# Gathering the expert blocks by token number instead of scattering tokens by place, in a fused graph-transformer layer

**Profile.** One profiled execution on the slowest core, in us unless ns is written; L12 is line 12 of the kernel. 1 busy time (PEld: TensorE's weight loads), 2 busy tenths in 40 slices (PEclk: granted clock), 3 DMA queues, 4 the chain that ended last, 5 costly groups with the idle time before them and its releaser, 6 DMA issues.

```text
span 1168.8 us, 13944 instructions
## 1 busy us (share of the span) xinstructions
PE 1017.0 (87%) x4912; PEld 739.4 (63%) x4912; DVE 768.0 (66%) x1356; ACT 377.7 (32%) x382; POOL 189.6 (16%) x132
## 2 busy tenths in 40 slices
PE   2969999999999998999999999998999895619772
PEld 2725646468888766876776676666666663617651
DVE  7377787862266576237788878877777539534667
ACT  2210101111212204111555555555546741503320
POOL 4320000002100420040050000000011103085113
PEclk9989999998999998999999999999999997559887
DMA  6100000001000013785702021020200220344330
GB/s 220 72 36 1 1 1 1 0 1 37 36 1 1 1 73 133 208 245 146 283 27 68 1 69 48 21 68 1 68 33 5 88 108 0 154 152 147 130 102 33
DMA packets 28765, 82.29 MB, mean 70 GB/s; under 512 B 5497, under 2 KB 5513, under 8 KB 26404
## 3 DMA queue, kind: packets, MB, share of 16 engines
q1 hardware_dynamic: 25748, 73.80, 19.9%
q0 software_dynamic: 2960, 7.71, 1.7%
HBM read 51.80 MB, written 31.59 MB: 71 GB/s over the span
## 4 chain that ended last, share of the span: by engine, by line
PE 69%; DVE 17%; ACT 6%; issue 4%; DMA 2%; POOL 1%; DVEq 0%; SPq 0%; POOLq 0%; ACTq 0%
PE W L759 9%; PE N L689 9%; PE W L700 7%; PE W L916 7%; PE W L818 6%; DVE piece_max L1576 4%; PE N L775 4%; PE W L896 3%; DVE pr_l L1659 3%; PE W L895 3%; PE N L864 2%; ACT pr L1181 2%; ACT pr_h L1183 2%; PE N L1033 2%; PE W L689 2%
## 5 line engine op out<-in xcount | busy, mean ns | idle before, releaser
L1576 DVE TENSOR_REDUCE piece_max<-N 128x1 f32<-128x512 f32 (+2 forms) x240 | 134.2, 588 | 40.2 <-PE N L865 39.1
L1659 DVE TENSOR_TENSOR pr_l<-pr,pr_h 128x1250 fp32r<-128x1250 f32 x80 | 118.5, 1481 | 38.6 <-ACT pr_h L1183 38.3
L1181 ACT ACTIVATE pr<-W 128x1250 f32<-128x1250 f32 x80 | 97.3, 1216 | 139.9 <-PE W L896 139.9
L1412 DVE TENSOR_SCALAR hot_src<-iota,edge_t 125x1280 bf16<-125x1280 f16 x177 | 101.0, 570 | 36.4 <-PE W L759 19.2
L759 PE MATMUL W<-hot_src,hot_dst 125*128 125x512 bf16 x531 | 112.0, 353 | 8.6 <-DVE hot_dst L1414 8.6
L1183 ACT ACTIVATE pr_h<-pr 128x1250 fp32r<-128x1250 f32 x80 | 99.9, 1249 | 2.5
L759 PEld LDWEIGHTS W<-hot_src,hot_dst 125*128 125x128 bf16 x531 | 40.3, 99 | 76.8 <-DVE hot_dst L1414 51.0
L597 POOL CAST w_h<-stage 128x2048 fp32r<-128x2048 f32 x8 | 15.4, 1925 | 332.7 <-PE N L689 227.7
L818 PE MATMUL W<-act_h,big 128*128 128x512 f32 (+3 forms) x240 | 64.5, 355 | 1.0 <-DVE big L1288 0.9
L864 PE MATMUL N<-big 128*128 128x512 f32 (+1 forms) x150 | 56.6, 377 | 9.5 <-DVE piece_max L1576 9.0
L916 PE MATMUL W<-pr_l,val_h 128*96 128x512 f32 (+2 forms) x240 | 61.5, 365 | 0.3
(11 more groups left out here) (342 smaller groups left out, 2293.2 us busy)
## 6 DMA issues: line engine op xcount, KB each, us to landing
stage<-in_w_all SPq DMA_DIRECT2D x10, 1024.0 KB, 4.8
qk_dram<-big SPq DMA_DIRECT2D x32, 320.0 KB, 4.4
expert_raw<-in_w_experts SPq DMA_DIRECT2D x8, 1024.0 KB, 5.8
big<-qk_dram SPq DMA_DIRECT2D x20, 320.0 KB, 7.8
tok_dram<-fill SPq DMA_DIRECT2D x17, 258.0 KB, 3.7
tok<-tok_dram SPq DMA_DIRECT2D x17, 258.0 KB, 3.9
res_dram<-fill SPq DMA_DIRECT2D x17, 256.0 KB, 3.7
acc<-res_dram SPq DMA_DIRECT2D x17, 256.0 KB, 4.2
```

What stands on the lines that cost most here:

```text
L1181: act.activation(pr[0:r, i % 2, 0:N], o_[0:r, 0:N], ACT.Exp).then_inc(drained["W0"], 1)
L1412: dve.tensor_scalar(hot_src[0:CE, b, 0:NP], iota16[0:CE, :], edge_t[:, 0, bass.ds(c + b, 1)], None, ALU.is_equal)
L1576: dve.tensor_reduce(piece_max[0:r, t, c:c + 1], o_[0:r, 0:min(c1, N) - c0], AX.X, ALU.max) \
L1659: dve.tensor_tensor(pr_l[0:r, i % 2, 0:N], pr[0:r, i % 2, 0:N], pr_h[0:r, i % 2, 0:N].bitcast(F32), ALU.subtract).then_inc(s_plo, 1)
```

**Starting point.**

| | before |
|---|---|
| median time, us | 1166.1 (1165.71 to 1166.35, 3 runs) |
| profiled execution: its own time, us | 1170.55 |
| profiled execution: span, us | 1168.8 |
| mean granted TensorE clock | 0.936 |
| TensorE busy | 1017.0 us (87%) |
| VectorE busy | 768.0 us (66%) |
| ScalarE busy | 377.7 us (32%) |
| GpSimd busy | 189.6 us (16%) |
| TensorE busy from 1014 to 1048 us | 1.15 of 34 us, clock 0.50 |

**Task.**

```python
xn = layernorm(x)                                        # x: 1250 tokens x 512, f32
x = x + sage_conv(xn, src, dst) + linear_attention_block(xn)
y = layernorm(x)
q, k, v = y @ Wq + bq, y @ Wk + bk, y @ Wv + bv          # 8 heads of 64
ctx = softmax(q k^T / 8) v                               # per head, 1250 x 1250
x1 = layernorm(y + ctx @ Wo + bo) * g1 + beta1
idx = argmax(x1 @ Wg + bg)                               # one of 8 experts for each token
h = gelu(x1 @ W1[idx] + b1[idx])                         # 512 -> 256
moe = h @ W2[idx] + b2[idx]                              # 256 -> 512
out = x + layernorm(x1 + moe) * g2 + beta2
```

**Change tried.** Tokens are stored to DRAM in token order, each tile as soon as it is normalised. The router works out for each row of each block which token belongs there: one-hot rows and columns are multiplied on TensorE, and VectorE turns the result into token numbers. GpSimd gathers blocks of tokens and residuals with them, 34 indirect loads, in place of 20 indirect stores and SyncE's 34 plain loads. The residual with its offset is made during the third head of attention through a two-tile buffer, in place of filling the places. The expert offsets of the blocks are packed in three words. GpSimd takes the low part of expert 3 as well, so VectorE has four experts, one of them ahead of the router. The projections of all ten tiles have banks of their own and are released tile by tile. The roots of the blocks' variances are taken by Newton steps on VectorE, without ScalarE, in six groups instead of five. Placements and semaphores are left out below.

```diff
...
 NE, HID = 8, 256
 UNITS = NH * T
 NB = (N + NE * (P - 1)) // P
-ROW = D + 4
+ROOT_SEED = 1597463007.0
 NO_TOKEN = 1 << 20
 EXPERT = 2 * KC * D
...
         EARLY, MIDDLE, LATE = [4], [5, 7, 3], [0, 1, 2, 6]
-        BY_POOL = [4, 5, 7]
-        BY_DVE = [3] + LATE
+        BY_POOL = EARLY + MIDDLE
...
                 load_stack(h)
                 if h == 2:
-                    sp.wait_ge(s_fillset, 2)
-                    for b in range(NB):
...
+                    sp.wait_ge(s_rawclear, 1)
                     for half in range(2):
...
                         sp.dma_start(bias_raw[half * NE:half * NE + 1, HID + D:], ffn_rows[1:2, :]).then_inc(s_braw, 16)
+                    for t in range(T + 1):
+                        if t < T:
+                            if t >= 2:
+                                sp.wait_ge(s_resout[t % 2], 16 * (t // 2))
+                            sp.dma_start(res_stage[0:rows(t), t % 2, :], x1_dram[cols(t), :]).then_inc(s_resin[t % 2], 16)
+                        if t:
+                            v = t - 1
+                            sp.wait_ge(s_resadd, t)
+                            sp.dma_start(res_dram[cols(v), :], res_stage[0:rows(v), v % 2, :]).then_inc(s_resout[v % 2], 16)
             def load_expert(e):
                 sp.dma_start(expert_raw[e][:, :], w_experts[e]).then_inc(s_raw[e], 16)
...
                 if e == 3:
                     sp.wait_ge(s_ctx, NH)
...
                 load_expert(e)
-            def load_block(n, part):
-                b = n % T
...
+            for t in range(T):
+                sp.wait_ge(s_tok, t + 1)
+                sp.dma_start(tok_dram[cols(t), :], tok[0:rows(t), t, :]).then_inc(s_tst, 16)
             for b in range(T):
-                sp.wait_ge(s_out[b], 16 * (2 if b + T < NB else 1))
+                sp.wait_ge(s_rb[b], 16 * (4 if b + T < NB else 2))
...
-            def fill_and_biases():
+            def biases_and_residuals():
                 wait_drained(pool, ("v", T - 1))
                 wait_filled(pool, ("v", T - 1))
-                pool.memset(fill[:, 0:D], 0.0).then_inc(s_fillset, 1)
-                pool.memset(fill[:, D:ROW].bitcast(I32), NO_TOKEN).then_inc(s_fillset, 1)
-                pool.memset(bias_raw[:, :], 0.0).then_inc(s_fillset, 1)
+                pool.memset(bias_raw[:, :], 0.0).then_inc(s_rawclear, 1)
                 pool.wait_ge(s_braw, 96)
...
                     pool.tensor_scalar(raw, raw, half_no[:, 0:1], None, ALU.mult).then_inc(s_bias, 1)
                     pool.wait_ge(s_bias, 4 * i + 3)
                     pool.tensor_tensor(part[:, :], raw, part[:, :].bitcast(F32), ALU.add).then_inc(s_bias, 1)
+                for t in range(T):
+                    r = rows(t)
+                    pool.wait_ge(s_resin[t % 2], 16 * (t // 2 + 1))
+                    pool.tensor_tensor(res_stage[0:r, t % 2, :], res_stage[0:r, t % 2, :], row_c[0:r, 5, :], ALU.add) \
+                        .then_inc(s_resadd, 1)
+                    pool.wait_ge(s_resadd, t + 1)
             for u in range(W_O + 1):
                 pool.wait_ge(s_stage, 16 * (u + 1))
...
                 if u == W_O:
                     pool.wait_ge(s_ctx, 6)
                     pool.wait_ge(s_bias, 12)
-                    pool.wait_ge(s_filled_dram, 32 * NB)
+                    for i in range(2):
+                        pool.wait_ge(s_resout[i], 16 * (T // 2))
...
-            pool.wait_ge(s_ids, 1)
-            pool.wait_ge(s_slot, 1)
...
+            def token_gather(n):
                 b = n % T
-                pool.wait_ge(s_tb[b], 16 * (n // T + 1))
+                if n >= T:
+                    pool.wait_ge(s_fin, n - T + 1)
+                pool.indirect_dma_start(out=tok[:, b, :], out_offset=None, in_=tok_dram[:, :],
+                                        in_offset=bass.IndirectOffsetOnAxis(ap=token_i[:, n:n + 1], axis=0),
+                                        bounds_check=N - 1).then_inc(s_tb[b], 16)
+            def residual_gather(n):
+                b = n % T
+                if n >= T:
+                    pool.wait_ge(s_rb[b], 32)
+                pool.indirect_dma_start(out=acc[:, b, :], out_offset=None, in_=res_dram[:, :],
+                                        in_offset=bass.IndirectOffsetOnAxis(ap=token_i[:, n:n + 1], axis=0),
+                                        bounds_check=N - 1).then_inc(s_rb[b], 16)
+            def block_out(n):
+                b = n % T
                 pool.wait_ge(s_fin, n + 1)
                 pool.indirect_dma_start(out=out[:, :],
-                                        out_offset=bass.IndirectOffsetOnAxis(ap=tok[:, b, D:D + 1].bitcast(U32), axis=0),
+                                        out_offset=bass.IndirectOffsetOnAxis(ap=target_i[:, n:n + 1], axis=0),
                                         in_=acc[:, b, :], in_offset=None, bounds_check=N - 1, oob_is_err=False) \
-                    .then_inc(s_out[b], 16)
+                    .then_inc(s_rb[b], 16)
+            pool.wait_ge(s_tst, 16 * T)
+            pool.wait_ge(s_u, T)
+            pool.wait_ge(s_tokid, 2)
+            for n in range(T):
+                token_gather(n)
+                if n:
+                    residual_gather(n - 1)
+            residual_gather(T - 1)
+            for n in range(NB):
+                block_out(n)
+                if 1 <= n <= NB - T:
+                    residual_gather(n + T - 1)
+                if n < NB - T:
+                    token_gather(n + T)
...
-                    end(last, ("sa3", t // 3))
-            for t in range(6, T):
-                end(project(begin(("sa", t)), t, range(KC)), ("sa", t))
+            for t in range(T):
+                if t in (6, 7):
+                    begin(("sa", t))
+                if t >= 8:
+                    pe.wait_ge(s_summed, t - 7)
+                project(sa_bank[t], t, [KC - 1] if t < 6 else range(KC)).then_inc(s_sa, 1)
...
             pe.wait_ge(s_route, 6)
-            pe.wait_ge(s_rconst, 8)
...
             last.then_inc(s_rank, 1)
-            for w in ("W0", "W1", "N0", "N1"):
-                pe.wait_ge(drained[w], used[w])
+            pe.wait_ge(s_tokt, T)
+            pe.wait_ge(s_hotrow, 1)
+            for t in range(T):
+                last = pe.matmul(token_bank[:, 0:2 * NB], row_hot[:, t, :], block_cols[:, t, :, :], start=t == 0,
+                                 stop=t == T - 1)
+            last.then_inc(s_inverse, 1)
             pe.wait_ge(s_expert, 1)
-            where = [pe.value_load(expert_i[0:1, n:n + 1], min_val=0, max_val=(NE - 1) * EXPERT) for n in range(NB)]
+            words = [pe.value_load(word_i[0:1, i:i + 1], min_val=0, max_val=8 ** 7 - 1) for i in range(3)]
+            where = [((words[n // 7] >> (3 * (n % 7))) & (NE - 1)) * EXPERT for n in range(NB)]
...
                 last.then_inc(s_xt, 1)
             def up(n):
+                where[n] = pe.snap(where[n])
                 pe.wait_ge(s_xtl, n + 1)
...
             pe.wait_ge(s_sel, 1)
             pe.wait_ge(s_elp, len(BY_POOL))
-            pe.wait_ge(s_el, len(BY_DVE))
+            pe.wait_ge(s_el, len(LATE))
             up(0)
...
-                act.sem_inc(s_tokt, 1)
+                               tokt_bank[t % 3].rearrange("p (k c) -> p k c", k=KC)[:, :, 0:r], ACT.Copy).then_inc(s_tokt, 1)
             for t in range(4):
                 u_of(t)
+            expert_hi(MIDDLE[0])
+            expert_hi(MIDDLE[1])
             context_hi(NH - 1)
             for t in range(4, T):
                 u_of(t)
-            sqrt_of_variance(0, 4)
-            expert_hi(5)
...
+            sqrt_of_variance(*TOKEN_GROUPS[0])
+            expert_hi(MIDDLE[2])
+            for t in range(T):
                 token_columns(t)
-            for e in LATE:
-                expert_hi(e)
+                if t == 2:
+                    sqrt_of_variance(*TOKEN_GROUPS[1])
+                if t == 4:
+                    sqrt_of_variance(*TOKEN_GROUPS[2])
+                if t in (3, 4, 6, 9):
+                    expert_hi(LATE[(3, 4, 6, 9).index(t)])
             act.wait_ge(s_blockis, 1)
...
-            def block_roots(g):
-                t0, t1 = GROUPS[g]
...
+            def minus_two_roots(var, out_ap, work):
+                step(dve.reciprocal(out_ap, out_ap))
+                step(dve.tensor_tensor(work, out_ap, out_ap, ALU.mult))
+                step(dve.tensor_tensor(work, work, var, ALU.mult))
+                step(dve.scalar_tensor_tensor(out_ap, work, -3.0, out_ap, ALU.add, ALU.mult))
+            def scaled_roots(t0, t1):
+                v, r, w = var2[:, t0:t1], rs2[:, t0:t1], root_w[:, t0:t1]
+                step(dve.tensor_scalar(v, mv2[:, t0:t1, 1], LN_EPS, None, ALU.add))
+                step(dve.tensor_scalar(r.bitcast(I32), v.bitcast(I32), -0.5, ROOT_SEED, ALU.mult, ALU.add))
+                for c in (-3.0, -12.0, -768.0):
+                    if t1 - t0 == 1:
```

(124 more changed lines are left out.)

153 lines of the change are left out of this document (57 added, 96 removed).

**Effect.** New time over old: 0.9728, so faster.

| | before | after |
|---|---|---|
| median time, us | 1166.2 (1165.7 to 1166.8, 4 runs) | 1134.3 (1132.0 to 1137.7, 4 runs) |
| profiled execution: its own time, us | 1170.55 | 1133.89 |
| profiled execution: span, us | 1168.8 | 1132.1 |
| mean granted TensorE clock | 0.936 | 0.952 |

The ratio after to before is 0.9728, 95% interval 0.9703 to 0.9754: 2.7% faster, or 31.9 us by the medians. The before execution that was profiled stands 4.4 us above its median, so the two traces differ by 36.7 us.

A forecast was written before the change was run, and what follows sets the result against it. The prediction took a chain across engines, with TensorE idling, to bound the program's end. From 1166 us it took 13, 9 and 22 and added 2, giving 1124; a slightly higher clock made it 1123 us, range 1106 to 1141.

The forecast's parts named there:

- The bound: End of the program: a chain across engines bounds it, and TensorE idles, working 1.15 us of 34 before the first up product.
- From the logits to the first up product: Behind the router: taking token stores off the path makes 31 us about 12, with 5.5 added; about 13 us saved.
- Ahead of the router: Before the logits: earlier expert splits, tiles released one by one and projections out of TensorE's way gain 8 to 10 us.
- In the blocks: TensorE's two 15.6 us stretches between transposes of period 4.6: earlier scaling and reloading without waiting remove both, 22 us.
- a reload that does not wait for the output: In the blocks: credited together with scaling two blocks earlier for removing both waits, 22 us for the two changes.
- Newton steps: Block roots: VectorE pays about 2.6 us a group against 1.0, ScalarE loses eight 1.28 us table loads; 2 us loss.
- The clock: Granted clock: may rise a little with the shorter idle stretch, taking the forecast from 1124 to 1123 us.
- The way to slower: Residual loop's ten trips, at 9 us each alone, hold SyncE 92 us, next head's load due at 65; 1172 us, slower 0.03.

**Why the prediction was right in direction and 11 us too low.**

The prediction was 1123 us, within 1106 to 1141; the changed kernel took 1134.3 us.

The main cause of the gain is that the blocks are scaled sooner, by Newton steps on VectorE instead of square roots on ScalarE two iterations later. That ends TensorE's two waits for a reused slot of the ten in which blocks are held. Made alone in the kernel before, it took the time from 1166.0 to 1149.6 us; taken back alone out of the changed kernel, it raised 1134.3 to 1148.4 us. Both edits change two things together, where the roots are taken and when the blocks are scaled. The trace of before speaks for the second: ScalarE's roots of the first four blocks were ready at 1080.5 us and VectorE took them up at 1086.8, having been given other work first, and the up products kept their period of 4.61 us while ScalarE loaded its tables at 1079.0 and 1081.6 us (1.28 us each). ScalarE's roots with an earlier scaling were not tried. With the scatters put back alone in place of the gathers, the changed kernel took 1142.2 us, 7.9 more (11.5 by the traces); the rest came ahead of the router.

- **The bound.** The prediction said that a chain across engines sets the end and TensorE idles in it. It holds: the span fell by 36.7 us between the two traces, and TensorE's busy time by 4.2 of them.
- **From the logits to the first up product: 31 us behind the indices fall to 12, and 5.5 are added ahead of them, about 13 us.** Right in size, and so was its reason. The traces show 31.3 to 13.6 us behind the indices and 5.3 us more ahead of them, 12.4 us net. One detail was off: it had VectorE's subtractions hold the second gather, as they had held the second scatter, and they held the first, because they began 0.5 us ahead of it (1013.59 and 1014.06 us). That they hold it was tested: with two of the three moved ahead of the router, the gather's instruction fell from 7.38 to 2.97 us and the time to 1127.9 us. The Trainium skill, "SBUF — State Buffer", section "SBUF: two separate sides", says that a DMA issued by GpSimd waits for its descriptors while VectorE runs an operation in a two-port mode, since that locks GpSimd out of the port pair that the two share. These runs agree in kind, but the page's section "Who interferes with whom" infers that VectorE's two-input tensor_tensor leaves descriptor writing free, and here such operations, 6.67 and 2.27 us of them, held an indirect DMA's instruction until they ended; the measurement decides.
- **Ahead of the router: 8 to 10 us.** Right in size: 2.1 us to the first sum and 8.0 us from there to the logits. The reasons named were the splits of two experts moved ahead into the last head, and the projected tiles released one by one. Each undone alone costs: with the splits moved back the kernel took 1138.5 us, 4.2 more (8.5 us by the traces), and with tiles released in threes and two late banks shared again 1141.7 us, 7.3 more. Together that is more than was gained; that either lets the other's wait come last would explain it, but the two were not undone together.
- **In the blocks: 15.6 us between two transposes less their period of 4.6, twice, 22 us.** This is the step that failed, by size; that the waits were there and that scaling sooner would end them was right. The 15.6 us lay between two rows of the chain of waits, and that chain had left TensorE in between: a block's transposes at 1084.96 us are not on it. TensorE's own timeline has gaps of 11.67 and 11.25 us between up products with a period of 4.61, 13.7 us lost, and 3.7 us more right behind them, where the granted clock was 0.68 and 0.65 for 6 us each. So 17.4 us could be had and not 22. The prediction also credited a reload that does not wait for the output. It is worth nothing that shows: with ScalarE's roots put back the gather still came 5.87 us late, and with Newton roots alone in the kernel before, where the reload waits, the blocks took 75.1 us as in the changed kernel (75.2).
- **Newton steps: 2 us of loss.** This term was too small: they cost TensorE 3.5 us in three gaps, so the blocks gained 14.1 us net (89.3 to 75.2) where 20 were forecast. The stretch from the last up product to the last output is 25.1 us before and 24.9 after, so they neither cost nor gain at the end.
- **The clock.** It rose, as the prediction said it might, but as a result: in the blocks the granted clock was 0.89 from 1050 to 1140 us before and 0.96 from 1026 to 1102 us after. What it gave is inside the 17.4 us: the slow stretches behind the two waits went with the waits. In the idle stretch ahead of the blocks it was 0.50, the 1.2 GHz level, in both.
- **The way to slower.** The prediction feared that the loop of residual loads, adds and stores in the third head would hold SyncE past the next head's load. Its last store was issued by 615.5 us, and that load at 626.5 us.

So the traces give 12.4 us from the logits to the first up product, 10.1 ahead of the logits and 14.1 in the blocks, which from 1166.2 is 1129.6 us. Of the other 4.7 us to 1134.3, 4.4 are the amount by which the profiled execution of the kernel before stood above that kernel's median; where it lost them is not settled. The end of attention lies between 932.1 and 938.6 us in the eight traces: at 936.0 to 938.6 with the residual loop, and at 932.1, 935.5 and 938.6 without. Whether the loop costs something there can't be told from that.

**What to carry to other kernels.**

Where a ring of buffers is reused, the stall is read on the waiting engine's own timeline, as the longest gap between like instructions less their period; two rows of the chain of waits may have a skipped instruction between them. What frees a slot is mostly the moment at which its last reader is allowed to run, so scaling in time was worth 14 us of the blocks here, and a reload that waits for nothing was worth none that shows. Work that can wait should not stand on VectorE right behind the index of an indirect DMA, nor on GpSimd beside a VectorE operation that others wait for.

**What the runs showed of the hardware.**

- One GpSimd subtraction of two SBUF tiles (128x2048, 4.6 us) held a VectorE operation for what was left of its length, however small that one was: 128x4 operations took 4.51, 4.42 and 4.55 us instead of 0.16, and with three subtractions in a row three operations took 4.57, 5.04 and 4.90 us instead of 0.16, 0.75 and 0.75. The Trainium skill, "SBUF — State Buffer", section "Who interferes with whom", says that whichever of the two issues first has the shared port pair for its whole instruction and the other blocks; the traces agree (GpSimd from 966.20 to 970.79 us, VectorE's 4-column operation from 966.26 to 970.81).
- Which VectorE operation was hit went by less than a microsecond. Where GpSimd's subtractions began at 944.50 and 944.71 us, ahead of the operation that TensorE waits for (945.19 and 945.54), they held that one, to 5.23 and 5.09 us, and the first sum came 26.2 and 28.7 us after attention. In the changed kernel's trace that operation had begun at 943.87, ahead of them (944.37); one at 950.86 us was held, and the first sum came after 19.6 us.
- The granted clock fell behind short waits of TensorE: after 6.37 and 5.96 us idle it was 0.68 and 0.65 over the next 6 us, and after 3.25 us idle (in the execution with the hold at 945.19 us) 0.50 over the next 5.
- The granted clock can stand at 0.50 while TensorE is busy 16.2 of 18 us (985 to 1003 us after, transposing and multiplying by 8 columns); the period per tile was then 2.45 us. It had been 1.00 from 960 to 977 us, with TensorE busy all the time, and was 0.50 from 982 us on, behind 4 us of which TensorE worked 2.7.
